# A transformer layer on eight cores: v's products move to other PSUM banks, a projection moves between them, and GpSimd's loads are reordered

## What was changed

In the units that make v, the second projection of q' goes to bank 4 as the first does, and is issued between v's fifth and sixth product; v's products go to banks 6, 7 (those of P V) and 5. The waits follow from the banks. On GpSimd, weight block 1 is loaded one unit later, weight block 2 in the last unit rather than after it, and tile 30 is normalised ahead of the wait for the last scores.

```diff
@@ -54,6 +54,11 @@
 def q_index(G, m):
 
     return ND * G + m
+
+
+def q_bank(n):
+
+    return 4 if n >= ND and (n - ND) // 2 in PAIR_STEP else 4 + n % 2
 
 
 def pairs_to(u):
@@ -257,11 +262,11 @@
                 e.wait_ge(act_wp, 16)
                 e.wait_ge(dve_wp, 16)
             if n >= 2:
-                e.wait_ge(act_proj, n - 1)
-            if G > 0 and m % 2 == 0 and pairs_to(4 * (G - 1) + m // 2 - 1) > 0:
-                e.wait_ge(dve_v, V_DVE * pairs_to(4 * (G - 1) + m // 2 - 1))
+                e.wait_ge(act_proj, n if q_bank(n) == 4 and G > 0 else n - 1)
+            if G > 0 and q_bank(n) == 5:
+                e.wait_ge(dve_v, V_DVE * pairs_to(n // 2 - 4) - 2)
             for dc in range(ND):
-                mm = e.matmul(bank(4 + n % 2), A[:, dc, m * P:(m + 1) * P], xT[G % NXT][:, dc, :],
+                mm = e.matmul(bank(q_bank(n)), A[:, dc, m * P:(m + 1) * P], xT[G % NXT][:, dc, :],
                               start=dc == 0, stop=dc == ND - 1)
             mm.then_inc(pe_proj, 1)
 
@@ -271,7 +276,7 @@
             x = xT[G % NXT]
             c0, c1 = (2 * n % 4) * P, (2 * n % 4 + 1) * P
             sx = XS[n % 2]
-            p, q, r = bank(4), bank(5), bank(6)
+            p, q, r = bank(6), bank(7), bank(5)
             lo, hi = slice(0, 512), slice(512, D)
 
             def product(out, a, b, start):
@@ -283,18 +288,19 @@
             if n == 0:
                 e.wait_ge(dve_bs, 1)
             e.wait_ge(dve_xs, n + 1)
-            e.wait_ge(act_proj, q_index(u // 4 + 1, 2 * (u % 4) + 1) + 1)
+            if u >= LAG + 1:
+                e.wait_ge(dve_res, u - LAG)
             if n > 0:
                 e.wait_ge(dve_v, V_DVE * n)
             product(p, x[:, 0:4, c0:c0 + P], B[:, 0:4, hi], True)
             product(q, x[:, 4:8, c1:c1 + P], B[:, 4:8, lo], True)
-            if u >= LAG + 1:
-                e.wait_ge(dve_res, u - LAG)
+            e.wait_ge(act_proj, q_index(u // 4 + 1, 2 * (u % 4)))
             product(r, sx[:, 0], BS[0], True)
             e.wait_ge(act_v, V_ACT * n + 1)
             product(p, sx[:, 1], B[:, 4:8, hi], False)
             e.wait_ge(dve_v, V_DVE * n + 1)
             product(q, sx[:, 2], B[:, 0:4, lo], False)
+            project_q(u // 4 + 1, 2 * (u % 4) + 1)
             e.wait_ge(act_v, V_ACT * n + 2)
             product(p, sx[:, 3], BS[1], False)
             e.wait_ge(act_v, V_ACT * n + 3)
@@ -325,7 +331,7 @@
             e.wait_ge(act_v, V_ACT * (u // 2 + 1))
             e.wait_ge(dve_v, V_DVE * (u // 2 + 1))
             if u + LAG in PAIR_STEP:
-                e.wait_ge(dve_v, V_DVE * pairs_to(u + LAG) - 2)
+                e.wait_ge(dve_v, V_DVE * pairs_to(u + LAG))
             if u == NU - 2:
                 e.wait_ge(act_v, V_ACT * NU // 2)
                 e.wait_ge(dve_v, V_DVE * NU // 2)
@@ -345,9 +351,10 @@
         for u in range(NU):
             if u // 4 + 1 < NB:
                 project_q(u // 4 + 1, 2 * (u % 4))
-                project_q(u // 4 + 1, 2 * (u % 4) + 1)
             if u in PAIR_STEP:
                 project_v(PAIR_STEP.index(u), u)
+            elif u // 4 + 1 < NB:
+                project_q(u // 4 + 1, 2 * (u % 4) + 1)
             scores(u)
             if u >= LAG:
                 attend(u - LAG)
@@ -488,25 +495,27 @@
 
         def evict(n, dst):
             e.wait_ge(pe_proj, n + 1)
-            e.copy(dst, bank(4 + n % 2)).then_inc(act_proj, 1)
+            e.copy(dst, bank(q_bank(n))).then_inc(act_proj, 1)
 
         for m in range(ND):
             evict(q_index(0, m), qT[0][:, m, :])
         for u in range(NU):
             G = u // 4 + 1
             if G < NB:
-                for m in (2 * (u % 4), 2 * (u % 4) + 1):
-                    evict(q_index(G, m), qT[G % 2][:, m, :])
+                m = 2 * (u % 4)
+                evict(q_index(G, m), qT[G % 2][:, m, :])
             if u in PAIR_STEP:
                 n = PAIR_STEP.index(u)
                 e.wait_ge(pe_v, V_MM * n + 1)
                 if n >= 2:
                     e.wait_ge(dve_v, V_DVE * (n - 1))
-                e.copy(VT[n % 2][:], bank(4)).then_inc(act_v, 1)
+                e.copy(VT[n % 2][:], bank(6)).then_inc(act_v, 1)
                 e.wait_ge(pe_v, V_MM * n + 4)
-                e.copy(V[2 * n % NV][:, 512:D], bank(4)).then_inc(act_v, 1)
+                e.copy(V[2 * n % NV][:, 512:D], bank(6)).then_inc(act_v, 1)
                 e.wait_ge(pe_v, V_MM * n + 5)
-                e.copy(V[(2 * n + 1) % NV][:, 0:512], bank(5)).then_inc(act_v, 1)
+                e.copy(V[(2 * n + 1) % NV][:, 0:512], bank(7)).then_inc(act_v, 1)
+            if G < NB:
+                evict(q_index(G, m + 1), qT[G % 2][:, m + 1, :])
             es = u % NE
             w = (u % NT + 1) * P
             e.wait_ge(dve_nmax, u + 1)
@@ -910,16 +919,18 @@
                 e.wait_ge(pe_proj, q_index(NB - 1, ND - 1) + 1)
                 e.wait_ge(pe_v, V_MM * NU // 2)
                 load_w(0)
+            if u == NU - 3:
                 load_w(1)
             if u >= LAG:
                 attended(u - LAG)
+            if u == NU - 1:
+                load_w(2)
             if u >= NU - 3:
                 for hp, op in (((0, 0), (0, 1), (0, 2)), ((0, 3), (0, 4), (1, 0), (1, 1)),
                                ((1, 2), (1, 3), (1, 4)))[u - (NU - 3)]:
                     w_sum(hp, op)
+        attended(NU - 2)
         e.wait_ge(pe_sc, NU)
-        load_w(2)
-        attended(NU - 2)
         w_sum(2, 0)
         w_sum(2, 1)
         attended(NU - 1)
```

## What the kernel has to compute

```python
q, k, v = x @ Wq, x @ Wk, x @ Wv
scores = q @ k.T, masked above the diagonal, / sqrt(1024)
x = layernorm(x + (softmax(scores) @ v) @ Wo)
h = silu(x @ wg.T) * (x @ wu.T)          # wg, wu, wd: int32 weights / 127, 3072 hidden
x = layernorm(x + h @ wd.T)
```

## The kernel as it stood

| what | before |
|---|---|
| time, median of 3 runs | 1451.13 us (1448.71 to 1451.43) |
| the profiled execution's own time | 1443.51 us |
| its span, slowest core (4) | 1441.7 us |
| spans of all eight cores | 1432.2 to 1441.7 us |
| mean granted TensorE clock | 0.990 to 0.994 |
| busy: TensorE, VectorE, ScalarE, GpSimd | 95%, 62%, 24%, 13% |
| chain that ended last: TensorE, DMA, issue, VectorE | 90%, 4%, 2%, 2% |

### Its profile

The page is one execution under the profiler, slowest core; times in us unless marked ns, Lnnn a source line. Parts: engine busy times, 40 slices in busy tenths (PEclk is TensorE's granted clock), DMA queues, the critical chain, the costliest instruction groups (busy, mean ns, idle before and its releaser), DMA issues.

```text
span 1441.7 us, 20007 instructions; the slowest of 8 cores (1432.2 to 1441.7 us)
## 1 busy us (share of the span) xinstructions
PE 1374.5 (95%) x6336; PEld 624.3 (43%) x6464; DVE 893.4 (62%) x1444; ACT 345.7 (24%) x563; POOL 185.3 (13%) x224
## 2 busy tenths in 40 slices
PE   6999999999999985999999999999999999999998
PEld 2444444444444432444444444444444444444443
DVE  1236444445544543666777787778777777777776
ACT  1132222212222111222222222222222221111111
POOL 5001100001100264950000000000000000000000
PEclk9999999999999997999999999999999999999999
DMA  9946834357764799413425544454254955555552
GB/s 145 167 85 136 173 91 99 101 125 155 157 138 107 124 213 129 110 45 74 88 85 141 127 122 116 139 129 119 65 161 127 312 204 203 202 203 200 206 202 86
DMA packets 144324, 202.11 MB, mean 140 GB/s; under 512 B 74976, under 2 KB 110304, under 8 KB 141152
## 3 DMA queue, kind: packets, MB, share of 16 engines
q1 hardware_dynamic: 126944, 145.77, 33.8%
q0 software_dynamic: 17280, 55.06, 21.2%
HBM read 141.03 MB, written 78.12 MB: 152 GB/s over the span
## 4 chain that ended last, share of the span: by engine, by line
PE 90%; DMA 4%; issue 2%; DVE 2%; POOL 1%; ACT 1%; DVEq 0%; SPq 0%; ACTq 0%; POOLq 0%
PE PS L366 40%; PE PS L438 19%; PE PS L264 8%; PE PS L279 7%; PE PS L315 7%; PE PS L339 7%; PE PS L247 3%; DMA ET<-E 1%; DMA wb<-wgu 1%; DMA wk<-wkt 1%; ACT qT L491 1%; DVE stats L562 0%; DMA ybf<-xr 0%; DVE xr L583 0%; POOL wq L828 0%
## 5 line engine op out<-in xcount | busy, mean ns | idle before, releaser
L339 PE MATMUL PS<-v,ET 128*128 128x512 bf16 x532 | 121.9, 382 | 7.1 <-DMA ET<-E 4.6
L315 PE MATMUL PS<-xT,qT 128*128 128x512 bf16 (+3 forms) x631 | 124.1, 347 | 0.4
L264 PE MATMUL PS<-xT,A 128*128 128x512 bf16 x498 | 114.3, 379 | 2.3 <-DVE B L558 1.1
L366 PE MATMUL PS<-ra,ws 128*128 128x512 bf16 x376 | 99.0, 384 | 18.2 <-DVE tmp L673 17.8
L366 PE MATMUL PS<-rb,ws 128*128 128x512 bf16 x376 | 98.4, 382 | 0.4
L366 PE MATMUL PS<-ra,wb 128*128 128x512 bf16 x378 | 97.8, 379 | 0.4
L366 PE MATMUL PS<-ys,wa 128*128 128x512 bf16 x376 | 97.5, 379 | 0.4
L366 PE MATMUL PS<-ys,wb 128*128 128x512 bf16 x376 | 97.5, 379 | 0.4
L366 PE MATMUL PS<-rb,wa 128*128 128x512 bf16 x376 | 97.5, 379 | 0.4
L366 PE MATMUL PS<-ys,ws 128*128 128x512 bf16 x376 | 90.0, 379 | 0.4
L438 PE MATMUL PS<-wds,hb 128*128 128x512 bf16 x377 | 85.1, 379 | 1.1 <-DVE xd L782 0.7
(11 more groups left out here) (139 smaller groups left out, 1940.8 us busy)
## 6 DMA issues: line engine op xcount, KB each, us to landing
hdram<-hst SPq DMA_DIRECT2D x48, 512.0 KB, 3.2
hb<-hdram SPq DMA_DIRECT2D x16, 1536.0 KB, 7.7
xr<-x SPq DMA_DIRECT2D x32, 512.0 KB, 4.2
ydram<-xr SPq DMA_DIRECT2D x32, 512.0 KB, 2.8
xd<-ydram SPq DMA_DIRECT2D x32, 512.0 KB, 7.8
out<-xd SPq DMA_DIRECT2D x31, 512.0 KB, 2.9
wdx<-wst POOLq DMA_DIRECT2D x12, 896.0 KB, 4.2
xT<-xt POOLq DMA_DIRECT2D x8, 1024.0 KB, 28.5
```

Source lines behind the costliest of these rows:

```text
L264: mm = e.matmul(bank(4 + n % 2), A[:, dc, m * P:(m + 1) * P], xT[G % NXT][:, dc, :], start=dc == 0, stop=dc == ND - 1)
L315: mm = e.matmul(bank(c, w), q[:, dc, j * P:(j + 1) * P], xT[(4 * s + c) % NXT][:, dc, 0:w], start=dc == 0, stop=dc == ND - 1)
L339: mm = e.matmul(bank(b0 + h), ET[u % NE][:, k, :], V[(s * NT + k) % NV][:, h * 512:(h + 1) * 512], start=k == 0, stop=k == t)
L366: mm = e.matmul(out, w[:, dc, :], y[:, dc, :], start=start and dc == 0, stop=dc == 3, skip_group_check=not start)
```

## Measured

The edit cost 0.74% of the run time.

The change made the kernel slower: 1456.03 us in the median against 1448.27 us for the kernel before, timed beside it on the same chip. The ratio is 1.0074, with a 95% interval of 1.0049 to 1.0099. By that ratio, and from the 1448.27 us, the cost is 10.7 us. The profiled execution took 1452.56 us, its slowest core (2) 1450.7 us.

What follows compares the result with a forecast made beforehand. The prediction took TensorE to bound the kernel, so its idle time counts. Its three terms summed as 3 - 10 - 4 = -11 us, giving 1440 us, with a range of 1428 to 1450.

Steps and rivals of the forecast that it cites:

- the third term: Transpose of E sharing the queues with two weight loads: one load going out 10 us later gains 4 of 4.6 us.
- The first term: v's products: the 15.1 us wait for ScalarE goes, the fifth product waits for VectorE instead; about 3 us slower in sum.
- The second term: 17.8 us gap before the second half's first weight sums: earlier block 2 and tile 30 gain 9 us, plus 1 us from clock.
- The named way to the other side: Wait for VectorE about 2 us at every pair (+16 us), block 2's landing unmoved: about 1457 us; chance of slower 0.09.

## Review

### Why the prediction was wrong

The forecast was 1440 us, 11 us faster; the kernel became 10.7 us slower (ratio 1.0074). The main cause is the later load of weight block 1 (2 x 512 KB), which stretched the DMA transpose of E, the exponentials, that TensorE needs for the attention of tile 28: made alone in the kernel before, that move raised the longest wait for such a transpose from 4.4 to 9.2 us on the eight cores to 8.0 to 20.2 us and cost 1.08% (about 15.6 us of 1444.66); with it alone undone in the changed kernel the ratio fell from 1.0074 to 0.999 (about 12 us).

- **The step that failed, the third term: "one of them now goes out 10 us later: 4 us" gained, of a 4.6 us wait.** Two weight loads shared the DMA engines with tile 28's transpose of E, and I took the harm to grow with the number of loads issued near it, so that moving one away must help. The move took it from one side of the transpose to the other, and that did harm. With both loads issued ahead of it the transpose took 17.7 to 21.9 us from issue to landing (the kernel before, the new products alone, and the change with the early load: eight cores each); with block 0 alone beside it (block 1 loaded some 27 us later still), 10.6 to 15.6 us; with block 1 issued 1.7 to 5.8 us behind it, 16.3 to 35.8 us (the change, and the later load alone), over 24 us on all but three of sixteen cores. The time from the first load's issue to the transpose's landing shows it too: about 26 us before (481.2 to 506.8, page's core), about 40 us after (488.9 to 529.2, core 2), for the same two loads and transpose. TensorE's wait, forecast to shrink from 4.6 us to almost nothing, was 19.4 us on the slowest core. The prediction named 10 us as the distance of the two loads and never set that instant against the transpose's issue at 485.9.
- **Not every core was hit, and the slowest core sets the time.** In the changed kernel the wait is 12 us or more on five cores and 4.2 or less on three, though block 1 was issued behind the transpose on all eight. It goes with how long the queue took to issue the transpose: 6.6, 6.7 and 7.0 us on the three, 8.6 to 16.0 on the five. That is no cause by itself: before, the queue took 14.9 to 17.0 us on every core, and the wait was 4.4 to 9.2. Core 5, which was spared, ended at 1428.5 us, sooner than any core before (1432.2 us and up), and that was worth nothing beside core 2 at 1450.7 us.
- **The first term, 3 us slower for the products, had the right mechanism in the main and was too small.** It said that v's fifth product would wait for VectorE's first addition instead of ScalarE. It does, in 14 of the 16 units that make v: 2.4 us in units 25 and 26, 0.75 us in most others. In units 4 and 20, 1.7 and 1.9 us of the 2.7 us are another wait that the prediction did not name: the products now begin in the banks of P V and stand until VectorE has added up the residual of the tile attended before. The waits grew from 15.1 to 19.0 us, by 3.9. The new order alone measured 1.0037, 5.3 us. Some of the rest is the clock: from 416 to 456 us all eight cores had a granted clock of 1.00 before, and with the new order alone four had 0.91 to 0.96, with a stretch at the lower level right after the wait of 2.4 us in unit 25 and, on one of them, in unit 26 too. The cores without such a stretch already issued tile 27's transpose 5.0 us later than before; about 1 us of that stands in none of these waits.
- **The second term, 10 us from the gap before the weight sums, had the right mechanism too.** It said that weight block 2, issued earlier, and tile 30, normalised ahead of a wait, would shorten the gap before the first weight sums. They cut it from 17.8 to 5.5 us between the slowest cores. But 17.8 us was the worst of eight cores, whose mean was 12.1; the mean was 10.8 with the new order of products alone and 6.1 with the earlier load of block 2 besides and block 1 loaded early. So 5 to 6 us, not 9, and by the ratios of these two (0.999 against 1.0037) 0.47%, 6.8 us. The 1 us that the term had for the clock was not measured by itself.
- **The named way to the other side, 1457 us, had the right time by luck.** It needed about 2 us of wait for VectorE at every pair and no gain at block 2; neither happened. Nor do its terms add up to 1457: 16 us more, with the second term gone and the third kept, make 1463 from 1451.

Taken one by one, the later load, the new order of products and the earlier block 2 add up within their intervals: 15.6 + 5.3 - 6.8 = 14.1 us against 10.7 measured (7.1 to 14.3 by the interval).

The Trainium skill, DMA: Bandwidth & Descriptors, "Queues, rings and completion order", says that each DMA engine takes turns between the queues that have work for it, a packet at a time. The trace agrees that two queues share the engines: while tile 28's transpose was under way on core 2 after (494.67 to 529.22 us), packets of the hardware queue, which the sync engine issues to, read as 65.5% of the sixteen engines' time and those of GpSimd's as 54.4% (packets overlap, so the two exceed 100%). That they take turns packet by packet is shown by no run here, and none shows how sharing makes 35 us of the transpose in one order and 21 in the other.

What stays open is why a load behind the transpose hurts more than one ahead, and why three cores were spared. Between the transpose's issue and its landing lie also a store and a transpose of y on the same queue, of which the latter took 16.98 us to issue on core 2 after, 5.91 us on core 5 and 3.16 us on the page's core before; whether the load slows the transpose itself or the traffic that piles up around it was not told apart.

### What to carry to other kernels

When a transfer is moved off a crowded stretch, set its new instant against the issue and the landing of every transfer that an engine waits for: here moving a 2 x 512 KB load by 10 us, to 5 us behind a transpose, cost 15.6 us, and moving it on past the transpose, by some 27 us, left a wait of up to 26.4 us at the last tile's. Read a wait on all cores before pricing it: the one on the page is the worst of eight (17.8 us against a mean of 12.1), and a fix is worth what it brings to the core that is slowest then. When work is pulled forward on the bounding engine, look for the next operand in line: the products left ScalarE's wait of 0.94 us and met VectorE's of 0.75, or 2.42 where VectorE had more to do.

### What the runs showed of the hardware

The same transpose of a 128 x 1664 tile landed after 10.6 to 15.6 us beside one weight load on GpSimd's queue, after 17.7 to 21.9 us with two issued ahead of it, and after 16.3 to 35.8 us with the second issued 1.7 to 5.8 us behind it (all cores of the profiled executions). While it was stretched, the DMA engines read as 118 to 135% busy at 88 to 127 GB/s (core 2 after, 510 to 530 us). From the transpose's issue to its landing, 119 GB/s passed there, 163 on core 5 of the same execution, which was spared, and 173 on the page's core before.

Waits of 2.4 us were followed by a lower clock on some cores and not on others. Granted clock (third value from the end) from 416 to 456 us, core 2 of the kernel after:

```profile
416.00:456.00 40.00, 34.72 (x147) 15.03 (x149) 17.72 (x32) 8.59 (x14) 2.85 (x6) 0.91 0.40 95
```

and core 5, with the same waits:

```profile
416.00:456.00 40.00, 35.05 (x168) 15.95 (x167) 18.61 (x33) 8.59 (x14) 2.84 (x6) 1.00 0.46 100
```

On core 2 the eight matmuls of a projection that took 1.89 us at full clock took 3.18 us behind the wait in unit 25. With the new order alone, cores without such a drop issued tile 27's transpose 5.0 us later than before (means over cores), those at 0.96 by 6.2 us and the one at 0.91 by 7.7 us: about 1.3 us a drop. The Trainium skill, TensorE: Matmul & The Clock Gate, "Part 1: The HAM clock gate", says that this gate knows two states only, half and full clock; the trace agrees, the fifth product's four matmuls of 512 columns taking 1.02 us in unit 25 on core 2 and, at the lower level, 1.87 us in unit 26.
